# Grouping mixed expert tiles two to a pair in a cross-attention and mixture-of-experts kernel

**Trace summary.** How to read it: one execution, slowest core, us unless ns; L and a number is a source line. 1 busy time by engine, 2 the same in 40 slices (tenths; PEclk the granted TensorE clock), 3 DMA queues, 4 the chain that set the end, 5 groups by cost and what they waited for, 6 DMA issues and landing times. The chain is left out here.

```text
span 508.9 us, 13314 instructions
## 1 busy us (share of the span) xinstructions
PE 500.3 (98%) x3945; PEld 429.2 (84%) x3945; DVE 365.0 (72%) x1199; ACT 285.3 (56%) x719; POOL 272.0 (53%) x344
## 2 busy tenths in 40 slices
PE   7999999999999999999999999999999999999997
PEld 6999999999998888888877888788887886887886
DVE  5557888999886847725476666766667677369997
ACT  5767767778777445224666666666765663210110
POOL 2000577777777788870266676666766667600000
PEclk9999999999999999999999999999999999999999
DMA  6466577767655228824566566666666662299996
GB/s 209 150 215 186 190 246 218 229 208 218 213 163 171 100 108 202 246 95 116 128 195 204 172 184 189 198 188 196 200 186 197 172 181 101 98 374 373 329 369 206
DMA packets 65956, 100.77 MB, mean 198 GB/s; under 512 B 9856, under 2 KB 52864, under 8 KB 65792
## 3 DMA queue, kind: packets, MB, share of 16 engines
q1 hardware_dynamic: 48704, 60.30, 40.9%
q0 software_dynamic: 12672, 35.41, 19.1%
q10 hardware_dynamic: 4512, 4.23, 2.6%
HBM read 55.92 MB, written 43.97 MB: 196 GB/s over the span
## 5 line engine op out<-in xcount | busy, mean ns | idle before, releaser
L483 POOL DMA_INDIRECT sent<-rows,slot x128 | 132.3, 1033 | 84.7 <-issue 83.4
L514 POOL DMA_INDIRECT returned<-arena,back x136 | 130.9, 962 | 85.6 <-DVE back L1631 48.5
L1102 PE MATMUL bank<-w_gu,arena 128*128 x416 | 83.7, 338 | 0.8 <-DVE resid L1271 0.3
L1102 PEld LDWEIGHTS bank<-w_gu,arena 128*128 128x128 f32 x416 | 65.8, 190 | 1.7 <-issue 1.4
L739 ACT ACTIVATE arena<-bank 128x192 f32<-128x192 f32 x68 | 22.3, 328 | 70.5 <-PE bank L1130 53.0
L1599 DVE TENSOR_SCALAR arena<-bank,back_to 128x256 f32<-128x256 f32 x136 | 59.0, 475 | 3.3 <-issue 3.3
L1582 DVE TENSOR_TENSOR arena<-bank,arena 128x192 f32<-128x192 f32 x68 | 24.2, 356 | 49.5 <-ACT arena L739 48.9
L541 ACT ACTIVATE act_t<-bank 128x512 f32<-128x512 f32 x24 | 14.4, 599 | 76.1 <-PE bank L808 76.0
L712 ACT COPY hnt<-w_gu 128x384 f32 x128 | 55.7, 509 | 0.0
L808 PE MATMUL bank<-w_hi_all,att_split 128*128 128x256 f32 x256 | 48.7, 292 | 0.0
L808 PE MATMUL bank<-hnt_rounded,ws_hi 128*128 128x512 f32 x160 | 48.4, 396 | 0.0
(11 more groups left out here) (216 smaller groups left out, 1063.5 us busy)
## 6 DMA issues: line engine op xcount, KB each, us to landing
arena<-returned SPq DMA_DIRECT2D x16, 1024.0 KB, 6.6
loaded<-sent SPq DMA_DIRECT2D x104, 134.0 KB
w_gu<-w_gate_up SPq DMA_DIRECT2D x32, 192.0 KB
sent<-rows SPq DMA_DIRECT2D x4, 1072.0 KB, 6.2
loaded<-sent SPq DMA_DIRECT2D x128, 33.5 KB
resid<-x SPq DMA_DIRECT2D x16, 256.0 KB, 3.8
att_plain<-ctx_t SPq DMA_DIRECT2D x16, 256.0 KB, 4.2
out<-resid ACTq DMA_DIRECT2D x7, 512.0 KB, 4.6
```

The lines of the kernel that those rows point to most:

```text
L483: pool.indirect_dma_start(out=sent, out_offset=bass.IndirectOffsetOnAxis(ap=slot[:, 2 * b + j, k:k + 1], axis=0), in_=rows[:, u, j, :], in ...
L514: pool.indirect_dma_start(out=returned, out_offset=bass.IndirectOffsetOnAxis(ap=back[:, t:t + 1], axis=0), in_=down_e[u][:, s, :], in_offs ...
L1102: last = pe.matmul(view[:, s, :], rows_t[:, s, c, :], w_gu[:, c, bass.ds(e[s - 2 + len(e)], 1), :] .rearrange("p e f -> p (e f)"), start=( ...
```

**Timings so far.**

- median of 3 runs: 512.95 us (510.81 to 512.98)
- the profiled execution: 511.27 us, span 508.9 us
- TensorE (PE) busy: 500.3 us, 98%
- weight loads (PEld) busy: 429.2 us, 84%
- VectorE (DVE) busy: 365.0 us, 72%
- ScalarE (ACT) busy: 285.3 us, 56%
- GpSimd (POOL) busy: 272.0 us, 53%
- granted TensorE clock: full in all 40 slices of the span

**Task.**

```python
logits = x @ router_weight.T                      # T=4096, H=256, E=32
topv, topi = top_k(softmax(logits), 4)
topv = topv / sum(topv)
combine = zeros(T, E); combine[t, topi] += topv
g = einsum('th,ehf->etf', x, w_gate)              # f = 96
u = einsum('th,ehf->etf', x, w_up)
act = silu(g) * u
out = einsum('te,etf,efh->th', combine, act, w_down)
out = out + sigmoid(x @ sgate_w) * (silu(x @ sw_gate) * (x @ sw_up) @ sw_down)
x = x + out
```

**Change tried.** The number of tiles of either kind stays as it is. Two mixed tiles now make one pair, every fourth pair from pair 3 on (16 pairs), and all other pairs have two whole tiles. The copies of expert weights have twice the places, one set for each tile of the pair. ScalarE makes the gate and up copies of the first tile three steps ahead and those of the second two steps ahead; the down copies of the first tile (now by VectorE alone, the four quarters over two steps) and of the second (by ScalarE, over two steps) follow one and two steps behind. The down copies now lie in `act_t`, and the third buffer for transposed activations has memory of its own. For a mixed pair TensorE reads no expert numbers. The tables of tile rows, experts and owners are laid out in the new order.

```diff
@@ -130,8 +130,8 @@
         w_lo = [by_chunk(w_lo_all, n) for n in range(4)]
         gt = [arena2[:, 512 * n:512 * n + 512].rearrange("p (s c q) -> p s c q", s=2, c=DC)
               for n in range(2)]
-        gu_copy = hnt[:, 0, 0:4 * DC * 2 * F].rearrange("p (q c f) -> p q c f", q=4, c=DC)
-        dn_copy = hnt[0:F, 1, 0:4 * D].rearrange("f (q d) -> f q d", q=4)
+        gu_copy = [hnt[:, s, 0:4 * DC * 2 * F].rearrange("p (q c f) -> p q c f", q=4, c=DC) for s in range(2)]
+        dn_copy = act_t[0:F, :, :].rearrange("f b w -> f (b w)").rearrange("f (s q d) -> f s q d", s=2, q=4)
         down_e = [arena2[:, 1024 + 512 * n:1536 + 512 * n].rearrange("p (s d) -> p s d", s=2)
                   for n in range(DOWNS)]
         act_e = [arena2[:, 3072 + 192 * n:3264 + 192 * n].rearrange("p (s f) -> p s f", s=2)
@@ -181,9 +181,10 @@
         chosen = [sb(f"chosen{n}", [P, 2, EXPERTS], F16) for n in range(2)]
         taken = [sb(f"taken{n}", [P, 2, EXPERTS], F16) for n in range(2)]
         slot_prod = sb("slot_prod", [P, 2, TOP, EXPERTS])
+        act_et_third = sb("act_et_third", [P, 2, P])
         act_et = [arena2[0:F, 3456:3712].rearrange("p (s q) -> p s q", s=2),
                   slot_prod[0:F, :, :, :].rearrange("p j k e -> p (j k e)").rearrange("p (s q) -> p s q", s=2),
-                  hnt[0:F, 1, 4 * D:5 * D].rearrange("p (s q) -> p s q", s=2)]
+                  act_et_third[0:F, :, :]]
         slot = sb("slot", [P, tiles, TOP], I32)
 
         upto = sb("upto", [EXPERTS, EXPERTS])
@@ -301,15 +302,15 @@
 
         def mixed(pair):
 
-            return (pair - FIRST_MIXED) % 2 == 0 and 0 <= (pair - FIRST_MIXED) // 2 < mixed_tiles
+            return (pair - FIRST_MIXED) % 4 == 0 and 0 <= (pair - FIRST_MIXED) // 4 < mixed_tiles // 2
 
         def mixed_until(pair):
 
-            return min(max((pair - FIRST_MIXED) // 2 + 1, 0), mixed_tiles)
+            return min(max((pair - FIRST_MIXED) // 4 + 1, 0), mixed_tiles // 2)
 
         def column_of(pair):
 
-            return 2 * pair + 3 * mixed_until(pair - 1)
+            return 2 * pair + 6 * mixed_until(pair - 1)
 
         def turned(pair):
 
@@ -321,7 +322,7 @@
 
         def tile_loads(pair):
 
-            return sum(5 if mixed(p) else 2 for p in range(pair % RING, pair + 1, RING))
+            return sum(8 if mixed(p) else 2 for p in range(pair % RING, pair + 1, RING))
 
         def quarter(q):
             return slice(QUARTER * q, QUARTER * q + QUARTER)
@@ -408,17 +409,17 @@
                 if pair % 4 == 0:
                     first = column_of(pair)
                     _, rows_at = nc.values_load_multi_w_load_instructions(
-                        tile_row[0:1, first:first + sum(5 if mixed(p) else 2 for p in range(pair, pair + 4))],
+                        tile_row[0:1, first:first + sum(8 if mixed(p) else 2 for p in range(pair, pair + 4))],
                         engines=[mybir.EngineType.SP], min_val=0, max_val=EXPERTS * tokens - QUARTER,
                         skip_runtime_bounds_check_because="a tile's first row is a row of an expert's "
                                                           "region, at most its count less a tile on")
                 at = rows_at[column_of(pair) - first:]
                 wait(sp, "turned_psum", pair - RING + 1)
                 wait(sp, "back_ready", (pair - RING) // 2 + 1)
-                for q in range(P // size):
-                    sp.dma_start(loaded[size * q:size * q + size, u, 0, :].bitcast(F32), sent[bass.ds(at[q], size), :]) \
+                for n in range(2 * P // size):
+                    s, q = divmod(n, P // size)
+                    sp.dma_start(loaded[size * q:size * q + size, u, s, :].bitcast(F32), sent[bass.ds(at[n], size), :]) \
                         .then_inc(tile_in[u], 16)
-                sp.dma_start(loaded[:, u, 1, :].bitcast(F32), sent[bass.ds(at[P // size], P), :]).then_inc(tile_in[u], 16)
 
             sp.wait_ge(S["worked_psum"], worked(pairs - 1))
             for u in range(DOWNS):
@@ -695,24 +696,23 @@
             def experts_to_copy(pair):
 
                 first = column_of(pair)
-                more = 7 if mixed(pair + 2) else 0
                 _, values = nc.values_load_multi_w_load_instructions(
-                    tile_expert[0:1, first:first + 4 + more], engines=[mybir.EngineType.Activation],
+                    tile_expert[0:1, first:first + 8], engines=[mybir.EngineType.Activation],
                     min_val=0, max_val=EXPERTS - 1,
                     skip_runtime_bounds_check_because="a tile's first row over the rows of a region "
                                                       "is the number of an expert")
-                copied_e[pair], copied_e[pair + 2] = values[0:4], values[7:11]
-
-            def copy_gate_up(pair, first=0, end=4):
+                copied_e[pair] = values
+
+            def copy_gate_up(pair, first, end):
                 if pair == FIRST_MIXED:
                     act.wait_ge(S["su_psum"], FB * (EARLY - 1))
                     act.wait_ge(S["expert_w"], 16 * EXPERTS)
-                wait(act, "worked_psum", pair - 1 if pair > FIRST_MIXED else 0)
+                wait(act, "worked_psum", pair - 3 if pair > FIRST_MIXED else 0)
                 for q in range(first, end):
-                    last = act.copy(gu_copy[:, q, :, :],
+                    last = act.copy(gu_copy[q // 4][:, q % 4, :, :],
                                     w_gu[:, :, bass.ds(copied_e[pair][q], 1), :]
                                     .rearrange("p c e f -> p c (e f)"))
-                if end == 4:
+                if end == 8:
                     last.then_inc(S["gu_copied"], 1)
 
             for g in range(2, EARLY):
@@ -722,7 +722,7 @@
                         act.wait_ge(S["tables_ready"], 9)
                         experts_to_copy(FIRST_MIXED)
                     if g == EARLY - 1 and f in (1, 2):
-                        copy_gate_up(FIRST_MIXED, 2 * f - 2, 2 * f)
+                        copy_gate_up(FIRST_MIXED, 4 * f - 4, 4 * f)
                 split_hn_hi(g + 1)
             split_hn_hi(EARLY + 1)
             split_hn_hi(EARLY + 2)
@@ -739,28 +739,32 @@
                 act.activation(act_e[pair % 2], gu_views[pair % 2][:, :, 0:F], ACT.Silu) \
                     .then_inc(S["gate_e_ready"], 1)
 
-            def copy_down(pair):
+            def copy_down(pair, first):
                 if pair == FIRST_MIXED:
                     act.wait_ge(S["down_w"], 16)
-                wait(act, "worked_psum", worked(pair - 2) if pair > FIRST_MIXED else 0)
-                for q in (2, 3):
-                    last = act.copy(dn_copy[:, q, :], w_dn[:, bass.ds(copied_e[pair][q], 1), :]
+                    wait(act, "shared_psum", EARLY)
+                wait(act, "worked_psum", worked(pair - 4) if pair > FIRST_MIXED else 0)
+                for q in (first, first + 1):
+                    last = act.copy(dn_copy[:, 1, q, :], w_dn[:, bass.ds(copied_e[pair][4 + q], 1), :]
                                     .rearrange("f e d -> f (e d)"))
-                last.then_inc(S["dn_copied_act"], 1)
+                if first == 2:
+                    last.then_inc(S["dn_copied_act"], 1)
 
             act.wait_ge(S["tables_ready"], 9)
             expert_gt(0)
             expert_gt(1)
             for pair in range(pairs):
                 expert_silu(pair)
-                if mixed(pair + 2) and pair + 2 > FIRST_MIXED:
-                    copy_gate_up(pair + 2)
+                for ahead in (3, 2):
+                    if mixed(pair + ahead) and pair + ahead > FIRST_MIXED:
+                        copy_gate_up(pair + ahead, 12 - 4 * ahead, 16 - 4 * ahead)
                 if pair + 2 < pairs:
                     expert_gt(pair + 2)
-                if mixed(pair + 3) and pair > 0 and (pair + 3 - FIRST_MIXED) % 4 == 0:
-                    experts_to_copy(pair + 3)
-                if mixed(pair - 2):
-                    copy_down(pair - 2)
+                if mixed(pair + 4) and pair + 4 > FIRST_MIXED:
+                    experts_to_copy(pair + 4)
+                for behind in (1, 2):
+                    if mixed(pair - behind):
+                        copy_down(pair - behind, 2 * behind - 2)
                 k = unit_after(pair - 1)
                 if k is not None and k < 2 * FB and k % 2 == 0:
                     wait(act, "sg_psum", FB * AMID + k // 2 + 1)
@@ -1077,9 +1081,11 @@
             pe.wait_ge(S["down_w"], 16)
 
             def experts_of(pair):
-                first = column_of(pair) + (4 if mixed(pair) else 0)
+                if mixed(pair):
+                    return None
+                first = column_of(pair)
                 _, values = nc.values_load_multi_w_load_instructions(
-                    tile_expert[0:1, first:first + (1 if mixed(pair) else 2)], engines=[mybir.EngineType.PE],
+                    tile_expert[0:1, first:first + 2], engines=[mybir.EngineType.PE],
```

(62 more changed lines are left out.)

**Estimate beforehand.** The prediction took TensorE, busy 98% of the span, to bound the expert stage. Its terms, -5.4 us for 16 fewer blocks and +0.5 us for copies ahead, summed to -4.9 us, about 508.0 us, range 505.5 to 511.5.

**Effect.** Run time went down by 1.7%.

The kernel after takes 502.87 us against 511.88 us of the kernel before on the same chip, a ratio of 0.9829 (95% interval 0.9802 to 0.9856): 1.7% faster, some 9 us, where 4.9 us were forecast and the range ended at 505.5 us.

The account below looks back on a forecast made before the run.

Parts of the forecast that it names:

- The main cause: Expert stage, TensorE's stream: mixed tiles cost at the borders of quarter-tile blocks; 16 blocks instead of 32 remove 5.4 us.
- The step that failed first: Expert stage, TensorE: each block of quarter tiles costs 0.34 us, so removing 16 saves 5.4 us.
- The step that failed second: Expert stage: a mixed step takes 3.01 us; TensorE's named waits total about 2 us, one of 0.3 us for ScalarE's copy.
- The charge for the copies ahead of the stage: Shared part ahead of the expert stage: the first eight gate/up copies fall there and cost perhaps 0.5 us.
- The strongest counter-case: Expert stage: ScalarE's lateness stalls each new mixed pair about 0.6 us, 9.6 us against 5.4 us gained, 517 us; slower 0.07.

**Why the prediction was wrong: the price of a block was read for the old neighbours, and the stretched steps were left out.**

The forecast was 508.0 us, a gain of 4.9 us in three terms: 16 blocks of quarter tiles fewer at 0.34 us (5.4 us), less 0.5 us for more copies ahead of the stage. The kernel went from 511.88 to 502.87 us (ratio 0.9829, 0.9802 to 0.9856), and the expert stage alone from 187.80 to 178.90 us.

**The main cause was named rightly.** TensorE bounds the stage, quarter matmuls side by side run at the pace of whole ones, and what a mixed tile costs is the way into and out of a block of them; two mixed tiles in one pair share one way in and one way out. Sixteen blocks in place of 32 make 7.0 of the 8.9 us that the stage lost. A step with two mixed tiles takes 3.02 us, one with a single mixed tile took 3.01 us. With whole matmuls in place of all quarter matmuls, and all copies and waits kept, the undisturbed steps of either kernel took 2.67 us, as steps without a mixed tile do. (Transposes put between the quarter gate/up and the quarter down matmuls of 15 steps of the new kernel cost it 8.95 us, or 0.60 us for each step, but 0.2 to 0.4 us of that is a new wait for ScalarE, so this gives no sharp price of a block.) The Trainium skill (TensorEngine Tiling (Array Packing), Tiling Modes, Key Properties) states that a change of the tiling mode, not just of the tile, drains TensorE. The trace agrees on leaving a block, where weight loading idles 0.41 us in both kernels; on entering one it idles 0.23 us behind whole matmuls and only 0.07 us behind transposes.

**The step that failed first: the price of a block was taken as fixed.** 0.34 us was read in steps where a block follows a whole gate/up matmul. In the new pairs it follows short transposes, and weight loading idles 0.07 us on the way in, not 0.23 us; four steps take 10.92 us, 0.24 us more than four whole ones. So the term is not 16 x 0.34 = 5.4 us but 32 x 0.34 - 16 x 0.24 = 7.0 us. That it is the way in is read from the starts of the matmuls: going in costs 0.12 us in the old kernel and 0.04 us net in the new one, coming out 0.21 and 0.20 us. The old kernel with its order changed, so that blocks were followed by transposes but still came from whole matmuls, agrees: a mixed and a whole step took 5.66 instead of 5.68 us. A way in from transposes was not tried by itself in the old kernel. With all quarter matmuls of the new kernel replaced by whole ones, its steps fell to 2.67 us and the stage lost 2.7 us, 3.7 us without one step that waited for rows, against 16 x 0.24 = 3.8 us; this confirms the 0.24 us.

**The step that failed second: the mixed step was read from one undisturbed example.** The prediction took the waits of TensorE in the stage as about 2 us and counted a single one of 0.3 us on ScalarE. But eight mixed steps of the old kernel were stretched, by 1.9 us in all over 3.01 us each. The cause of seven is a register load of expert numbers in ScalarE's stream, 2.7 to 3.2 us at every second turn, ahead of a silu, the weight copies and the copy of turned rows that TensorE waits for; the eighth, 0.4 us of the 1.9 us, stands behind such a load of VectorE. With the numbers loaded only once the old kernel took 508.63 us (ratio 0.9949) and its stage 185.94 us; with the loads begun at a column that is a multiple of four, and so at most 1.5 us long on ScalarE, 509.14 us (ratio 0.9956) and 185.84 us. The new kernel loads 8 numbers instead of 11, in a step without copies, and none of its steps is stretched. The two corrected terms, 7.0 and 1.9 us, make the 8.9 us that the stage lost.

**The charge for the copies ahead of the stage was not paid.** 0.5 us was set against the gain for them. The stage begins 0.27 us later than before, but the shared matmuls at 196 us, ahead of those copies, already ran that much later (196.75 against 196.47 us).

**The strongest counter-case did not come.** ScalarE does occupy 5.91 us over two steps of TensorE, as forecast (5.90 us), and the two quiet steps take that up: TensorE waits for it nowhere in the stage. The room was narrow: in the mixed step shown, the copy of turned rows ended 0.2 us before TensorE needed it.

**What stays open.** That SyncE's row loads were the next limit of the old arrangement is seen only in the old kernel with whole matmuls in place of its quarter matmuls: TensorE waited 4.4 us for rows, and 3.4 us were gained where 32 blocks at 0.34 us make 10.9 us. Whether the row loads fall behind because of SyncE's own register loads, mostly 2.7 to 3.5 us each in the old kernel, and by turns at most 1.4 us and 2.9 to 3.4 us in the new, was not tried.

**What to carry to other kernels.**

Price a change of the array's tiling by its neighbours: measure the way in and the way out where the block will stand, not where it stands now, and keep blocks together next to short instructions. Compare the mean of a step over the whole stage with the step that you read: the 0.06 us between them in the mixed steps, times their number, was a term of its own here, with a cause on another engine's sequencer. And look at what comes behind the stage before you count on the next gain: with whole matmuls in place of the new kernel's quarter matmuls the stage took 2.7 us less, but the kernel still took 503.35 us, as in the profiled execution a wait of 3.79 us for VectorE and a lower granted clock behind the stage took it back.

**What the runs showed of the hardware.**

A register load of several numbers takes very different times by where it begins. The numbers have four bytes each. On ScalarE 8 numbers took 0.55 us from a column that is a multiple of four and 2.0 to 2.2 us from a column two behind such a one (no others occur here); 11 numbers took 1.2 to 1.3 us or 2.7 to 3.2 us; on VectorE 4 numbers took 0.35 or 1.1 to 1.3 us. When the loads of the old kernel were begun at a multiple of four, 11 to 13 numbers on ScalarE took 1.0 to 1.5 us. The Trainium skill (DMA: Bandwidth & Descriptors, Latency and other measured facts) gives about 600 ns as the floor of a `tensor_load`; the 0.35 us of VectorE lie below it, and the measurement decides. Such loads are sequencer instructions: they count in no busy share, and the idle time that they cause was put down to another engine.
